# Two transformer layers in a fused kernel: the next item's projections issued ahead of the value product, and the second norm's transposes ahead of the output projection

**Trace summary.** The page is one execution under the profiler, slowest core; times in us unless marked ns, Lnnn a source line. Parts: engine busy times, 40 slices in busy tenths (PEclk is TensorE's granted clock), DMA queues, the critical chain, the costliest instruction groups (busy, mean ns, idle before and its releaser), DMA issues.

```text
span 1358.8 us, 29660 instructions
## 1 busy us (share of the span) xinstructions
PE 1223.0 (90%) x9504; PEld 1083.1 (80%) x9504; DVE 1039.9 (77%) x3091; ACT 1005.3 (74%) x2805; POOL 516.6 (38%) x741
## 2 busy tenths in 40 slices
PE   4999849999999999999858999999957999899997
PEld 2899739999999999999846778888854666678886
DVE  4788656777777777778779999999867887677775
ACT  1445439999999999999837778888855988566665
POOL 1455412433233333323354442222227652245555
PEclk7999869999999999999969999999997999999999
DMA  7000030000000000000000000000001000000001
GB/s 284 4 11 10 9 119 2 4 3 3 5 3 3 4 3 3 3 4 4 1 28 16 13 13 2 1 8 9 10 14 28 18 17 2 1 12 12 25 14 31
DMA packets 23689, 25.80 MB, mean 19 GB/s; under 512 B 2016, under 2 KB 22496, under 8 KB 23152
## 3 DMA queue, kind: packets, MB, share of 16 engines
q1 hardware_dynamic: 23536, 23.91, 5.6%
HBM read 21.70 MB, written 2.20 MB: 18 GB/s over the span
## 4 chain that ended last, share of the span: by engine, by line
PE 31%; DVE 12%; issue 6%; ACT 5%; POOL 1%; DMA 0%; POOLq 0%; DVEq 0%; ACTq 0%
PE bank L251 5%; PE bank L1083 4%; PE bank L252 4%; PE bank L1452 4%; PE bank L253 4%; PE bank L1016 2%; DVE w_d L1579 2%; PE bank L1028 2%; PE bank L1039 2%; PE bank L1093 1%; DVE xn L315 1%; DVE st L278 1%; PE bank L323 1%; ACT w_a L1470 1%; DVE w_d L1183 1%
## 5 line engine op out<-in xcount | busy, mean ns | idle before, releaser
L830 ACT ACTIVATE w_ab<-bank,pb 128x256 f32<-128x256 f32 x512 | 259.8, 507 | 17.5 <-PE bank L253 16.4
L921 DVE TENSOR_TENSOR lo_b<-w_ab,hi_b 128x512 fp32r<-128x512 f32 x256 | 183.9, 718 | 115.0 <-ACT hi_b L831 111.5
L831 ACT ACTIVATE hi_b<-bank,pb 128x256 fp32r<-128x256 f32 x512 | 262.4, 513 | 0.0
L938 POOL TENSOR_TENSOR sT<-sT,w_b 128x256 f32<-128x256 f32 x112 | 107.4, 959 | 251.4 <-DVE w_b L856 251.2
L251 PE MATMUL bank<-xp_hi,w_hi 128*128 128x256 f32 x512 | 167.3, 327 | 4.0 <-ACT hi_b L831 3.9
L251 PE MATMUL bank<-hi_b,w_hi 128*128 128x256 f32 x512 | 143.2, 280 | 0.3 <-DVE lo_b L921 0.3
L253 PE MATMUL bank<-xp_hi,w_lo 128*128 128x256 f32 x512 | 143.2, 280 | 0.0
L252 PE MATMUL bank<-xp_lo,w_hi 128*128 128x256 f32 x512 | 143.1, 280 | 0.0
L253 PE MATMUL bank<-hi_b,w_lo 128*128 128x256 f32 x512 | 142.9, 279 | 0.0
L252 PE MATMUL bank<-lo_b,w_hi 128*128 128x256 f32 x512 | 142.9, 279 | 0.0
L299 POOL TENSOR_TENSOR ve<-mv,epsilons 128x2 f32<-128x2 f32 x128 | 34.6, 270 | 226.8 <-DVE mv L282 226.7
(11 more groups left out here) (252 smaller groups left out, 3733.1 us busy)
## 6 DMA issues: line engine op xcount, KB each, us to landing
pw<-in_pw SPq DMA_DIRECT2D x1, 4096.0 KB, 14.2
gate<-modrow SPq DMA_DIRECT2D x64, 64.0 KB, 2.8
modb<-modrow SPq DMA_DIRECT2D x32, 128.0 KB, 2.9
X<-in_x SPq DMA_DIRECT2D x4, 512.0 KB, 10.8
out<-X SPq DMA_DIRECT2D x8, 256.0 KB, 3.0
pd<-in_pd SPq DMA_DIRECT2D x1, 1993.0 KB, 10.0
pa<-in_pa SPq DMA_DIRECT2D x1, 1921.5 KB, 10.1
pc<-in_pc SPq DMA_DIRECT2D x2, 773.5 KB, 5.1
```

Source lines behind the costliest of these rows:

```text
L830: nc.scalar.activation(r_b[:, k % 2, x], src, ACT.Relu, bias=bias)
L831: ins = nc.scalar.activation(hi_b[:, k % 4, x], src, ACT.Relu, bias=bias)
L921: nc.vector.tensor_tensor(out=lo_b[:, k % 4, :], in0=r_b[:, k % 2, :], in1=hi_b[:, k % 4, :].bitcast(fp32), op=ALU.subtract).then_inc(SB[" ...
L938: nc.gpsimd.tensor_tensor(out=sT[:, p, :], in0=sT[:, p, :], in1=gated_b[:, e % 2, :], op=ALU.add).then_inc(SB["s"], 1)
```

**Starting point.**

- median of 3 runs: 1361.32 us
- profiled execution: time, span: 1360.74 us, 1358.8 us
- TensorE matmuls (PE) busy: 1223.0 us (90%)
- VectorE (DVE) busy: 1039.9 us (77%)
- ScalarE (ACT) busy: 1005.3 us (74%)
- GpSimd (POOL) busy: 516.6 us (38%)
- value product (L1028), first and last start: 704.6 us, 991.8 us

**Task.**

```python
h = _layernorm(x) * (1 + ca) + sa
def _layer(x, ...):                                # x: 256 x 128 per item, NH = 2 heads of 64
    xl = _ln(x, ln1_g, ln1_b)
    q, k, v = xl @ wq + bq, xl @ wk + bk, xl @ wv + bv     # each 128 x 128
    q, k = rotary(q), rotary(k)                            # here a product with a table
    probs = softmax(q @ k.T / sqrt(64))                    # per head, 256 x 256
    x = x + (probs @ v) @ wo
    xl2 = _ln(x, ln2_g, ln2_b)
    hid = xl2 @ w1 + b1                                    # 512 wide
    hid = hid * sigmoid(1.702 * hid)
    return x + hid @ w2
x = x + ga * two_layers(h)
```

**Patch.** On TensorE alone, inside a round: the q, k and v projections of i-2 stand ahead of the value product of i-4, and the second norm's turns of i-5 stand ahead of the output projection of i-4. Nothing is added or removed; the lists of the other engines, the waits and the banks are the same.

```diff
@@ pe_c, step(s), after the scores of s-3
-                if s.live(4):
-                    b, p = s.b(4), s.p(4)
-                    pe.wait_ge(S["pt0"], S.n("pt0", b + 1))
-                    pe.wait_ge(S["pt1"], S.n("pt1", b + 1))
-                    pe.wait_ge(S["z2"], S.n("z2", b - 3))
-                    pe.wait_ge(S["z1"], S.n("z1", b))
-                    for h in range(2):
-                        for c in range(NT):
-                            ins = nc.tensor.matmul(banks[7][h * 64:(h + 1) * 64, 0:T],
-                                                   vt[:, p, c, h * DH1:(h + 1) * DH1], PTc[:, h, c, :],
-                                                   start=(c == 0), stop=(c == 1), tile_position=(0, h * 64))
-                    ins.then_inc(S["av"], 1)
                 if s.live(2):
                     pk = pc[s.layer(2)]
                     b, p = s.b(2), s.p(2)
...
                     ins.then_inc(S["v_mm"], 1)
                 if s.live(4):
+                    b, p = s.b(4), s.p(4)
+                    pe.wait_ge(S["pt0"], S.n("pt0", b + 1))
+                    pe.wait_ge(S["pt1"], S.n("pt1", b + 1))
+                    pe.wait_ge(S["z2"], S.n("z2", b - 3))
+                    pe.wait_ge(S["z1"], S.n("z1", b))
+                    for h in range(2):
+                        for c in range(NT):
+                            ins = nc.tensor.matmul(banks[7][h * 64:(h + 1) * 64, 0:T],
+                                                   vt[:, p, c, h * DH1:(h + 1) * DH1], PTc[:, h, c, :],
+                                                   start=(c == 0), stop=(c == 1), tile_position=(0, h * 64))
+                    ins.then_inc(S["av"], 1)
+                if s.live(5):
+                    pe.wait_ge(L["h"], L.n("h", s.b(5) + 4))
+                    pe.wait_ge(L2["h"], L2.n("h", s.b(5)))
+                    norm_transpose(pe, L2, 1, s.b(5), s.p(5), banks[0])
+                if s.live(4):
                     pk = pc[s.layer(4)]
                     b = s.b(4)
                     pe.wait_ge(S["at"], S.n("at", b + 1))
...
                     ins.then_inc(S["wo"], 1)
-                if s.live(5):
-                    pe.wait_ge(L["h"], L.n("h", s.b(5) + 4))
-                    pe.wait_ge(L2["h"], L2.n("h", s.b(5)))
-                    norm_transpose(pe, L2, 1, s.b(5), s.p(5), banks[0])
                 if s.live(6):
```

**Forecast.** It took a closed loop of ScalarE's own work plus a 2.6 us wait to bound every stage at about 10.6 us a round; 4 + 14 + 14 = 32 us, plus perhaps 1 us at the start, gave 1393 us, range 1382 to 1403.

**After the run.** Slower: a run takes 2.8% more time than it did.

The changed kernel takes 1398.05 us (median of 4 runs, 1397.31 to 1401.66) against 1360.63 us (1358.07 to 1361.49): a ratio of 1.0282, 95% interval 1.0264 to 1.0300, or 37.4 us more. The profiled execution, 1401.66 us with a span of 1399.8 us, is the longest of the four.

A forecast was written before the change was run, and what follows sets the result against it.

The forecast's parts named there:

- The mechanism: ScalarE's wait for the value product, now behind projections that need hT, grows from 0.8 to 2.6 us a round.
- The loop: In every stage, a closed loop of ScalarE's own work plus 2.6 us, about 10.6 us a round.
- the 0.1 us that was taken off: In the middle stage's round, a small gap that vanishes, about 0.1 us off 8.85 + 1.8.
- the term for the start of the block: At the block's start, where rounds are longer, the change adds perhaps 1 us.
- the clock: Granted clock 1.00 in all three stage windows, also where TensorE idles, and expected to stay.
- the second norm's turns cost and gain nothing: Turns ahead of the output projection fill part of the wait for the attention output, at no cost or gain.
- The way to the other side: TensorE's own 8.85 us still sets the round, ScalarE using unseen slack: 1361 us; chance of the same 0.03.
- the settled rounds: Three stages growing by some 0.5, 1.75 and 1.4 us a round over about 8, 8 and 10 rounds: 32 us.

**Why the prediction was right, and where its sum was off.**

**The mechanism was right.** The prediction said that ScalarE would wait 2.6 us in place of 0.8 us for the value product, since the projections, now ahead of it, need hT, and hT is the last thing that ScalarE makes in a round. The wait is 2.71 us in each of the 26 rounds between the filling and the draining of the pipeline, against 0.82 us in a settled round before. With ScalarE's own work of 7.8 us a round it makes the new round of 10.5 us. Of the 1.89 us more, about 0.4 us is the value product's new start behind hT (hT ends at 874.20, and TensorE has idled 0.33 us when it goes on at 874.26), and 1.5 us are the q, k and v projections themselves (874.26 to 875.76). With the projections alone put ahead the kernel took 1399.1 us, as much as with the whole change (1398.05 us): this move is the cause of the whole slowdown. With the v projection alone put back behind the value product the wait fell by 0.45 us and the round by 0.44 us, and the kernel took 1382.66 us. That is the mark of a closed loop: what is added to it is added to every round. With hT evicted ahead of the turned probabilities, so that TensorE no longer stops for it, a third of the loss came back: 1385.81 us.

**The loop binds in all stages.** The prediction gave about 10.6 us a round for all three stages; they have 10.52 us. The middle stage grew by 1.67 us a round where the wait grew by 1.89, since smaller gaps of ScalarE's shrank, by more than the 0.1 us that was taken off. Against the old rounds of 10.07, 8.85 and 9.19 us it counted 4 + 14 + 14 = 32 us with 8, 8 and 10 rounds; measured by the starts of the attention output's eviction they grew by 4.1 + 13.4 + 12.0 = 29.5 us. The last stage was 9 rounds long, not 10.

**The step that was off is the term for the start of the block.** The prediction added "perhaps 1 us" for the first rounds, where rounds were longer. They cost 1.8 + 7.4 = 9.2 us: the block's first attention output was evicted 1.8 us later than before, and the four rounds behind it took 7.4 us more. These rounds were not longer than the settled ones before; the starts of the eviction stood 6.9, 9.7, 8.6 and 10.1 us apart, and in the changed kernel 10.0, 10.1, 12.2 and 10.5 us. ScalarE's waits for the value product grew there from 2.87, 1.42, 3.06 and 0.77 us to 4.32, 4.51, 4.57 and 4.33 us, more than in a settled round. A part of it is the granted clock. Windows of rounds at the start in the kernel before (length; busy time of PE, PEld, DVE, ACT, POOL; granted clock, DMA share, GB/s):

```profile
706.10:713.00 6.90, 5.58 (x39) 3.97 (x39) 5.82 (x32) 4.14 (x13) 1.75 (x5) 1.00 0.09 22
713.00:722.80 9.80, 7.71 (x41) 4.95 (x42) 9.19 (x40) 5.17 (x16) 5.68 (x12) 0.83 0.05 14
722.80:731.40 8.60, 7.08 (x53) 5.74 (x54) 7.27 (x32) 7.79 (x24) 2.73 (x6) 1.00 0.05 15
```

And in the changed kernel:

```profile
707.90:717.90 10.00, 7.47 (x39) 5.08 (x40) 7.45 (x35) 4.14 (x13) 4.05 (x8) 0.83 0.02 6
717.90:728.00 10.10, 7.91 (x41) 5.33 (x42) 7.69 (x36) 5.05 (x16) 4.13 (x8) 0.83 0.05 16
728.00:740.10 12.10, 9.16 (x53) 6.62 (x53) 8.95 (x38) 7.75 (x23) 4.47 (x8) 0.86 0.06 12
```

Three of these rounds of the changed kernel are below 1.00 where one was. A fall costs about 1.5 us: in the first of them the scores and the q and k projections took 2.02 and 1.52 us at the lower level (712.69 to 716.23) against 1.07 and 0.97 us at 2.4 GHz. Two more falls are about 3 of the 9.2 us, by this estimate. The kernel with the v projection alone put back bears it out: its second and third round of the filling kept a granted clock of 1.00 and took 7.96 and 10.28 us, against 10.05 and 12.15 us at 0.83 and 0.86 in the changed kernel. Of these 4.0 us less, twice 0.45 us are the v projection's, and about 3 us are left for the clock. The other 6 us go with the longer waits; no run took them apart. The prediction had looked at the clock only in the three settled stages, where it did stay at 1.00.

**The rest of the argument.** That the second norm's turns cost and gain nothing ahead of the output projection was right: with them alone moved the kernel took 1360.84 us, a ratio of 1.0008 (0.9998 to 1.0018). The way to the other side, slack in ScalarE that would take up the later start and leave 1361 us, is not there: of each 10.5 us round ScalarE works 7.8 and waits 2.71 for what its own hT sets off. The total of 1393 us was 5 us under the measured 1398.05 us, and the range of 1382 to 1403 us held it. The start term was 8 us too small and the settled rounds 2.5 us too large, so two errors offset each other in part. The terms of the sum, 32 and 1 us on top of 1361, make 1394 and not 1393.

The Trainium skill, in "PSUM — Partial Sum Buffer", section "Engine vs sequencer instructions", says that ScalarE's queue is "strict FIFO" and that matmuls start and complete in program order. The traces agree: the exponentials, whose row maxima were ready at 875.57 in one round of the changed kernel, start at 877.28, behind the eviction that waited until 876.91, and the value product waits behind the projections though its probabilities were evicted at 873.75.

**What to carry to other kernels.**

When pieces of a static list are swapped, full busy time on the engine whose list is touched doesn't make the order neutral. Ask for each piece that moves forward which operand of it is made last, by whom, and what that engine waits for next; if the answer leads back to the piece that moved behind, a loop can close, and its length is the sum of the other engine's own work in a round and the new wait: here 7.8 + 2.7 us in all three stages. Waits elsewhere in that engine's list may vanish in return, so a stage that had them loses less. Here the value product had its operand 0.45 us earlier (873.75 against 874.20) than the projections had theirs and was what ScalarE waited for, so it had to go first; the projections' results were needed only later. Count the filling rounds of a pipeline by themselves: here they cost 9.2 of the 38.5 us, a part of it by a lower clock.

**What the runs showed of the hardware that was not expected.**

While the pipeline filled, TensorE ran for a part of three rounds at the lower of its two levels, 1.2 GHz. Matmuls of the changed kernel in its timeline:

```profile
711.14 1.18 PE L1093 MATMUL bank<-pm,w_a 128*128 128x128 f32 x8 [1.98 <-DVE w_a L1217]
712.69 2.08 PE L1016 MATMUL bank<-qk 64*128 64x256 f32 x8
714.71 1.69 PE L1027 MATMUL bank<-hT,pc 128*128 128x256 f32 x4
...
732.65 1.14 PE L1016 MATMUL bank<-qk 64*128 64x256 f32 x8
735.84 1.60 PE L1027 MATMUL bank<-hT,pc 128*128 128x256 f32 x4 [2.04 <-ACT hT L1167]
737.23 1.06 PE L1032 MATMUL bank<-pc,hT 128*128 128x128 f32 x4
738.22 1.83 PE L1043 MATMUL bank<-w_a,vt 128*64 128x256 f32 x8
```

In both places TensorE had idled, 1.98 us for the probabilities and 2.04 us for hT. Behind the first gap the scores took 2.02 us (712.69 to 714.71) where a settled round has 1.07; behind the second the eight matmuls of the value product took 1.76 us (738.22 to 739.98) where they take 1.02 us in a settled round. Such a gap alone did not always bring the lower level. In the kernel with the v projection alone put back, TensorE idled as long in the next two rounds, and what followed ran at 2.4 GHz: behind 1.96 us the scores took 1.07 us (722.35 to 723.42), and behind 2.04 us the q and k projections took 1.06 us up to the value product (733.69 to 734.75), as in its settled rounds (743.77 to 744.83). Once the pipeline was full, gaps of 0.2 to 0.7 us a round, with TensorE busy 74.52 of 84.20 us, left the clock at 1.00. The Trainium skill, "TensorE: Matmul & The Clock Gate", section "What's actually happening", says that the gate has two states and follows how busy the engine has been. The traces agree on the two states: the same scores take 2.02 or 1.07 us, and the windows show 0.83 to 0.86 where a round has both and 1.00 in the settled ones.
